# Mixture-of-experts routing: tokens scatter their rows to a region per expert, in three groups of batches, and blocks are loaded by register address

## The chip, the cores and the metric

The kernel runs on one core of a Trainium2 chip. The metric is device time in microseconds. One execution was recorded by the hardware profiler; all rows below are of that execution. Times in rows count from the start of its span.

## The reference

The input is x, 8 batches of 128 tokens with 128 features. There are four steps.

```
P   = sinkhorn(x, r, c)                       # 31 steps of u, v; a 128x128 plan per batch
x   = x + attention(P)                        # 16 heads of 8, softmax, output projection
h   = (w * c / norm) @ x                      # one 128x128 matrix per batch
xf  = layernorm(h) * ln_w + ln_b
e   = argmax(xf @ router)                     # one of 8 experts per token
s   = sigmoid(max(xf @ router))
y   = down[e] @ (silu(s xf @ gate[e]) * (s xf @ up[e]))     # hidden size 256
out = x + h + y + shared_down(silu(xf @ sh_gate) * (xf @ sh_up))
```

Each of the 1024 tokens goes to one expert. The kernel works them in 15 blocks (8 + 8 - 1) of 128 rows, each block of one expert; this is enough for any split of the tokens.

## The kernel before, in words

Each engine has a program of its own, and semaphores order them by hand. There are four stages.

1. Sinkhorn loop (16 to 103 us): 31 rounds of small matmuls on TensorE, with VectorE inverting and GpSimd testing for convergence. SyncE has issued all loads and a fill of the spare output rows (`zero_row`) ahead of it.
2. Attention loop (113 to about 172 us): 32 steps t, each of 4 heads of one batch (`G = 4` steps per batch). In a step TensorE makes scores (L658), transposes the exponentials (L669) and makes the weighted sums (L684); VectorE makes the row maximum (L916) and subtracts it (L923); ScalarE takes the exponential (L554) and copies the transposes out twice (L319); GpSimd makes the second half of a split in two 16-bit parts (L470). The work of a finished batch is strung into later steps by a lag: `due(t, 8)` gives the batch whose step this is. So go o9 (`merge`, L954), its division (L977), the transposes and products L725, L729, L737, and the copy to `h_sb` (L568) with `bn_stats` (L963).
3. Routing and shared expert (about 172 to 201 us). Layer norm goes by halves of 4 batches: `variances` (L930, L932), a root on ScalarE (L305), `normalize` (L940), transposes, `features` (L945), `logits` (L698). GpSimd adds `y_sb = x2 + h_sb` for all batches in one instruction (L475). Behind the second half's logits, VectorE finds the chosen expert for all 8 batches (L1001 to L1006), TensorE counts ranks (L748 to L753), VectorE makes a slot for each token (L1013 to L1024), and then turns the map around: 0/1 matrices (L1026 to L1037) and 8 matmuls (L763) give for each slot its token, as `gather_index` and `scatter_index`. Meanwhile SyncE stores the 1024 rows (128 features and the score) to `token_rows` in DRAM (L345). The shared expert (`shared(k, up)`, L708; `shared_hidden`, L995; down products L773) is placed between.
4. Blocks (from 201 us). For each block j GpSimd gathers 128 rows by an indirect DMA (L481), 10 blocks ahead (`AHEAD`); TensorE transposes them, VectorE scales them (`to_features`, L1067), gate, up and down products follow, ScalarE copies the result to `block_out` (L594), and GpSimd adds it to the output rows by an indirect DMA with an accumulate (L491). Between the first five of these scatters GpSimd issues the last five gathers:

```
for j in range(BLOCKS):
    pool.wait_ge(block_out_ready, j + 1)
    g.indirect_dma_start(out=out, ... scatter_index[:, j:j + 1] ..., compute_op=ALU.add)
    if j + AHEAD < BLOCKS:
        gather(j + AHEAD)
```

## Time and profile before

| | us |
|---|---|
| median of 3 runs | 247.65 (247.16 to 247.67) |
| the profiled execution: its own time | 246.65 |
| its span, first to last instruction | 244.9 |
| attention loop, last split on GpSimd ends | 172.15 |
| first gather starts on GpSimd | 194.69 |
| first block's rows scaled, start | 201.28 |
| first scatter starts | 207.47 |
| last scatter starts | 240.21 |

A row of the timeline has start, duration, engine, line, operation, its operands with partitions x elements, a count, and in brackets the idle time of the engine just before it with what ended it. PEld is the weight load of TensorE. "issue" is time in which the engine waited for nothing that the profile shows. A name ending in q is an engine's sequencer.

### The profile page before, as it was taken

What the parts mean: (1) busy time and instruction counts of PE and PEld (TensorE: products, weight loads), DVE (VectorE), ACT (ScalarE), POOL (GpSimd) and SP (SyncE); (2) the same over time, 40 slices, a digit from 0 to 9 for tenths busy, and PEclk for the clock granted to TensorE, in tenths of its full rate; (3) what the DMA queues carried; (4) which work ended last, traced back from release to release, by engine and by line L of the source; (5) the groups of instructions that cost most, each with busy time, mean ns of one, the idle gap of its engine ahead of it and who ended that gap; (6) DMA issues with size and microseconds to landing.
All of it is one profiled execution on the core that took longest, in us unless ns stands there. A gap on an engine that the chain in (4) does not pass through costs nothing.

```text
span 244.9 us, 7151 instructions
## 1 busy us (share of the span) xinstructions
PE 167.9 (69%) x2312; PEld 130.3 (53%) x2312; DVE 158.8 (65%) x553; ACT 103.6 (42%) x284; POOL 133.5 (55%) x280
## 2 busy tenths in 40 slices
PE   0116666566665666598999999994847889995700
PEld 0115555555555555474666666764535378984500
DVE  0586676666766667748999999996675955552100
ACT  4841000010000100149899999998332205563400
POOL 3263333333333333589598977666130177888884
PEclk9999999999999999999999999998555999999965
DMA  7995869200000000000000000000002044234333
GB/s 183 250 388 45 35 35 31 9 0 0 0 0 0 0 0 0 0 3 1 3 0 3 0 3 0 4 1 0 3 0 72 14 95 102 33 44 47 32 34 30
DMA packets 10526, 9.18 MB, mean 37 GB/s; under 512 B 1312, under 2 KB 10016, under 8 KB 10256
## 3 DMA queue, kind: packets, MB, share of 16 engines
q1 hardware_dynamic: 6832, 6.51, 15.2%
q0 software_dynamic: 2640, 1.98, 7.0%
q10 hardware_dynamic: 1040, 0.52, 0.8%
q8 instruction: 7, 0.11, 0.2%
q14 instruction: 7, 0.06, 0.1%
HBM read 6.97 MB, written 3.02 MB: 41 GB/s over the span
## 4 chain that ended last, share of the span: by engine, by line
PE 29%; issue 27%; POOL 23%; DVE 10%; POOLq 4%; ACT 2%; DMA 2%; SPq 1%; DVEq 0%; ACTq 0%
PE bank L658 10%; POOL out_dram L491 9%; PE bank L669 4%; POOL u_now L403 3%; POOL u_diff L407 3%; POOL u_diff L405 3%; POOL u_prev L412 2%; POOL block_rows L481 2%; PE bank L684 2%; DMA modT_sb<-modT_dram 2%; PE bank L634 2%; PE bank L708 1%; POOLq L401 1%; PE bank L773 1%; DVE shifted L923 1%
## 5 line engine op out<-in xcount | busy, mean ns | idle before, releaser
L470 POOL TENSOR_TENSOR probsT<-probsT 128x512 f16<-128x512 f32 x32 | 37.0, 1160 | 14.3 <-ACT probsT L319 14.2
L619 PE MATMUL bank<-inv,kr 128*128 128x1 bf16 (+1 forms) x744 | 24.8, 166 | 22.6 <-DVE inv L877 16.7
L525 ACT ACTIVATE moved_each<-bank 128x8 f32<-128x8 f32 x31 | 5.5, 178 | 76.1 <-PE bank L628 76.1
L619 PEld LDWEIGHTS bank<-inv,kr 128*128 128x128 bf16 x744 | 22.2, 104 | 25.2 <-DVE inv L877 19.2
L319 ACT ACTIVATE probsT<-bank 128x512 f16<-128x512 f32 x64 | 34.7, 604 | 0.0
L658 PE MATMUL bank<-kT_head,qT_group 128*128 128x512 f32 x64 | 34.0, 616 | 0.7 <-DVE shifted L923 0.7
L403 POOL TENSOR_TENSOR u_now<-r_sb,inv 128x8 f32<-128x8 f32 x31 | 7.2, 231 | 41.4 <-DVE inv L877 39.6
L491 POOL DMA_INDIRECT out_dram<-block_out,scatter_index x15 | 23.5, 1570 | 4.6 <-issue 4.6
L669 PEld LDWEIGHTS bank<-ident,probs 128*128 128x128 f32 x128 | 15.7, 141 | 18.0 <-ACT probs L554 9.1
L481 POOL DMA_INDIRECT block_rows<-token_rows_dram,gather_index x15 | 14.7, 980 | 18.3 <-DVE gather_index L1045 14.0
L619 PE MATMUL bank<-inv,kcT 128*128 128x1 bf16 (+1 forms) x744 | 24.2, 165 | 0.0
L880 DVE TENSOR_TENSOR inv<-inv 128x8 f32<-128x8 f32 x124 | 21.1, 170 | 4.3
L916 DVE TENSOR_REDUCE neg_max<-bank 128x4 f32<-128x512 f32 x32 | 21.9, 685 | 2.9 <-PE bank L658 2.7
L872 DVE TENSOR_TENSOR_SCAN sums<-bank,floor 128x32 f32<-128x32 f32 x62 | 13.8, 223 | 15.0 <-PE bank L619 15.0
L619 PEld LDWEIGHTS bank<-inv,kcT 128*128 128x128 bf16 x744 | 22.5, 104 | 0.5
L923 DVE TENSOR_TENSOR shifted<-bank,neg_max 128x512 f32<-128x512 f32 x32 | 21.9, 685 | 0.7
L554 ACT ACTIVATE probs<-shifted 128x512 f32<-128x512 f32 x32 | 20.6, 643 | 3.1 <-DVE shifted L923 3.0
L669 PE MATMUL bank<-ident,probs 128*128 128x128 f32 x128 | 19.3, 273 | 1.8 <-ACT probs L554 1.8
L628 PE MATMUL bank<-moved,ones_bf 128*128 128x8 bf16 x31 | 5.9, 189 | 16.3 <-POOL moved L411 16.3
L877 DVE RECIPROCAL inv<-sums 128x8 f32<-128x8 f32 x62 | 12.6, 204 | 2.1
L628 PEld LDWEIGHTS bank<-moved,ones_bf 128*128 128x128 bf16 x31 | 3.2, 105 | 18.9 <-POOL moved L411 18.9
L1075 DVE SCALAR_TENSOR_TENSOR hmid<-bank,block_rows,silu 128x256 f32<-128x256 f32 x15 | 7.3, 484 | 9.0 <-ACT silu L589 9.0
(191 smaller groups left out, 342.6 us busy)
## 6 DMA issues: line engine op xcount, KB each, us to landing
gu_sb<-gate_up_dram SPq DMA_DIRECT2D x1, 2304.0 KB, 10.1
down_sb<-down_dram SPq DMA_DIRECT2D x1, 1152.0 KB, 12.4
out_dram<-zero_row_dram SPq DMA_DIRECT2D x1, 960.0 KB, 37.8
token_rows_dram<-rows SPq DMA_DIRECT2D x2, 258.0 KB, 3.9
xT_sb<-xT_dram ACTq DMA_DIRECT2D x1, 512.0 KB, 5.0
x_sb<-x_dram SPq DMA_DIRECT2D x2, 256.0 KB, 4.6
out_dram<-y_sb SPq DMA_DIRECT2D x2, 256.0 KB, 2.5
block_rows<-token_rows_dram,gather_index POOLq DMA_INDIRECT x15, 3.1
```

The source lines that it names most:

```text
L319: nc.scalar.activation(copy, bank[2 + t % 2][:], ACT.Copy, scale=P_SCALE).then_inc(pt_ready, 1)
L403: g.tensor_tensor(u_now[:], r_sb[:], inv[:, 1, 0, :], ALU.mult).then_inc(u_taken, 1)
L470: g.tensor_tensor(probsT16[:, t % RING, 1], probsT[:, t % RING], probsT16[:, t % RING, 0], ALU.subtract).then_inc(split_done, 1)
L481: g.indirect_dma_start(out=block_rows[:, j, :], out_offset=None, in_=token_rows, in_offset=bass.IndirectOffsetOnAxis(gather_index[:, j:j + ...
L491: g.indirect_dma_start(out=out, out_offset=bass.IndirectOffsetOnAxis(scatter_index[:, j:j + 1], 0), in_=block_out[:, j, :], in_offset=None ...
L554: nc.scalar.activation(probs[:, t % 2], shifted[:, t % 2], ACT.Exp).then_inc(prob_done, 1)
L619: last = mm(out[:, COLS * b:COLS * b + PARTS - k], upper(matrix[:, k, b, :]), upper(inv[:, side, 0:PARTS - k, b:b + 1]).rearrange("p k b - ...
L658: mm(bank[t % 2][:], qT_group[:, q, b, :], kT_head[:, :, b, :], start=True, stop=True).then_inc(s_mm, 1)
L669: last = nc.tensor.transpose(bank[2 + t % 2][:, P * hh:P * hh + P], probs[:, t % 2, hh, :], ident[:])
L880: v.tensor_tensor(inv[:, side, k, :], inv[:, side, k - 1, :], upper(inv[:, side, k - 1, :]), ALU.subtract).then_inc(ready, 1)
L916: v.tensor_reduce(neg_max[:, t % 2], bank[t % 2][:].rearrange("p (h k) -> p h k", h=HG), AX.X, ALU.max, negate=True).then_inc(max_done, 1)
L923: v.tensor_tensor(shifted[:, t % 2], bank[t % 2][:].rearrange("p (h k) -> p h k", h=HG), neg_max[:, t % 2].unsqueeze(2).broadcast_to([P, H ...
```

## The change

The map from slots to tokens is no longer turned around. Each expert has a region of 8 blocks in a DRAM tensor `slot_rows` (67 blocks of 128 rows; a row is 130 words: features, score, and the row number of the output). A token's slot is its rank among the tokens of its expert plus the start of the region. GpSimd sends each batch's 128 rows to their slots by an indirect DMA without an accumulate (8 of them, in groups of 4, 3 and 1 batches). SyncE fills `slot_rows` with spare row numbers early (9 DMAs, 8576 rows of 520 bytes), later reads the 15 block starts into registers and loads each block by a plain DMA at a register's address. The scatter to the output takes its row numbers from the last column of the loaded block. Slots of the first four batches are found while the attention's last batches are finished; their variances, inverse roots (a power of -0.5) and normalized rows are made by GpSimd inside the attention loop, and the scores by two powers on GpSimd. `y_sb` is added on GpSimd batch by batch. `features` moves from VectorE to ScalarE. Products and transposes of a batch get shorter lags (9 and 11 steps in place of 10 and 12).

```diff
+GROUPS = ((0, 4), (4, 7), (7, 8))
+REGIONS = E * B + E - 1
...
-            for half in range(2):
-                sp.dma_start(token_rows[...], rows[:, bs, :]).then_inc(rows_stored, 16)
+            sp.wait_ge(fill_made, 2)
+            for e in range(E):
+                sp.dma_start(slot_rows[P * B * e:P * B * (e + 1), :]..., block_rows[:, e:e + 1, :].broadcast_to(...))
+            sp.dma_start(slot_rows[P * B * E:P * REGIONS, :]..., block_rows[:, E:BLOCKS, :])
+            sp.wait_ge(starts_ready, 1)
+            _, start_of = nc.values_load_multi_w_load_instructions(row_start[0:1, :], engines=[SP], ...)
+            sp.wait_ge(slots_filled, 16 * (E + 1))
+            sp.wait_ge(rows_stored, 16 * B)
+            def load(j):
+                sp.dma_start(block_rows[:, j, :], slot_rows[bass.ds(start_of[j], P), :]).then_inc(rows_in[j], 16)
+            for j in range(4): load(j)
+            store(0); store(1)
+            for j in range(4, BLOCKS): load(j)
...
 # GpSimd, start
+            g.memset(block_rows[:], 0.0).then_inc(fill_made, 1)
+            g.iota(block_rows[:, :, P + 1].bitcast(I32), pattern=[[P, BLOCKS]], base=B * P, channel_multiplier=1)
...
 # GpSimd, attention loop, step t
+                b = due(t, 15)     # b < 4 only
+                    g.tensor_scalar(var_eps[:, b:b + 1], mv[:, b, 1:2], LN_EPS, None, ALU.add)
+                    g.tensor_tensor(rstd[:, b:b + 1], var_eps[:, b:b + 1], minus_half[:], ALU.pow)
+                b = due(t, 16)     # b < 4 only
+                    g.tensor_scalar(rows[:, b, 0:P], h_sb[:, b, :], mv[:, b, 0:1], rstd[:, b:b + 1], subtract, mult)
+                b = due(t, 17)
+                    rest(b)        # y_sb[:, b] = x2[:, b] + h_sb[:, b]
...
-            g.tensor_tensor(y_sb[:], x2[:], h_sb[:], ALU.add).then_inc(rest_ready, 1)
-            pool.wait_ge(rows_stored, 32)
-            pool.wait_ge(gather_ready, 1)
-            for j in range(AHEAD): gather(j)
+            for b in range(HB, B - 1): rest(b)
+            pool.wait_ge(slots_filled, 16 * (E + 1))
+            for grp in range(3):
+                scores_of(grp)     # pow(1/e, best); + 1; pow(., -1): waits best_ready
+                scatter_rows(grp)  # waits normed[grp], slot_ready; one indirect DMA per batch
+            rest(LAST)
             pool.wait_ge(out_filled, 16 * 3)
             for j in range(BLOCKS):
                 pool.wait_ge(block_out_ready, j + 1)
-                g.indirect_dma_start(out=out, ... scatter_index[:, j:j + 1] ..., compute_op=ALU.add)
-                if j + AHEAD < BLOCKS:
-                    gather(j + AHEAD)
+                g.indirect_dma_start(out=out, ... block_rows[:, j, P + 1:P + 2].bitcast(U32) ..., compute_op=ALU.add)
...
 # TensorE behind step 31
+            norm_transposes(0, bank[0]); o_transpose(6); weighted(30); y_product(6); weighted(31); h_product(6)
+            logits(0); o_transpose(7); y_product(7)
+            known_ranks(0, ...); h_product(7); new_ranks(0, ...)
+            norm_transposes(1, bank[4]); logits(1); shared(0, 0)
+            norm_transposes(2, bank[5]); shared(0, 1); logits(2)
+            known_ranks(1, ...); new_ranks(1, ...); known_ranks(2, ...); counted(0..6)
+            shared(1, 0); counted(7); new_ranks(2, ...); shared(1, 1)
+            # shared(2, *), shared(3, *), down products, blocks as before
...
 # VectorE behind step 31
-            variances(1); normalize(1); features(1)
-            # choice for 8 batches, slots, reached, at_block, at_lane, gather_index, scatter_index
+            merge(6); denominators(6); divide(6); moments(5); residual(6)
+            merge(7); denominators(7); divide(7); moments(6); variances(1); top(0); residual(7); choice(0)
+            normalize(1); moments(7); variances(2); slots(0, ...); normalize(2)
+            top(1); choice(1); top(2); choice(2); slots(1, ...); shared_hidden(0); slots(2, ...)
+            # then ten small instructions on one partition: used, blocks, gaps, sums_to, end, passed,
+            # block_expert, skipped, skip, row_start; expert_index; then shared_hidden(1), (2), (3)
...
 # ScalarE behind step 31
+            evac(31); feature_copy(6); features(0); h_copy(5); h_copy(6); feature_copy(7)
+            root(1); h_copy(7); root(2); features(1); features(2)
```

## Rows read from the trace of the kernel before

**Rows 1.** The page: busy time by engine (part 1), chain that ended last (part 4).
```profile
PE 167.9 (69%) x2312; PEld 130.3 (53%) x2312; DVE 158.8 (65%) x553; ACT 103.6 (42%) x284; POOL 133.5 (55%) x280
...
PE 29%; issue 27%; POOL 23%; DVE 10%; POOLq 4%; ACT 2%; DMA 2%; SPq 1%; DVEq 0%; ACTq 0%
```

**Rows 2.** Timeline of the last stretch: start, duration, engine, line, operation, idle before it.
```profile
205.85 0.27 ACT L594 COPY block_out<-bank 128x128 f32<-128x128 f32 x1 [0.62 <-PE bank L820]
...
207.47 1.63 POOL L491 DMA_INDIRECT out_dram<-block_out,scatter_index  x1 [0.30 <-issue]
...
207.59 0.27 ACT L594 COPY block_out<-bank 128x128 f32<-128x128 f32 x1 [0.72 <-PE bank L820]
...
223.44 1.59 POOL L491 DMA_INDIRECT out_dram<-block_out,scatter_index  x1 [0.30 <-issue]
...
240.21 1.55 POOL L491 DMA_INDIRECT out_dram<-block_out,scatter_index  x1 [0.30 <-issue]
```

**Rows 3.** GpSimd's instructions by line and shape, whole span: busy us, mean ns.
```profile
L470 POOL TENSOR_TENSOR probsT<-probsT 128x512 f16<-128x512 f32 x32 | 37.0, 1160 | 14.3 <-ACT probsT L319 14.2
L491 POOL DMA_INDIRECT out_dram<-block_out,scatter_index x15 | 23.5, 1570 | 4.6 <-issue 4.6
L481 POOL DMA_INDIRECT block_rows<-token_rows_dram,gather_index x15 | 14.7, 980 | 18.3 <-DVE gather_index L1045 14.0 <-issue 4.0 <-ACT block_out L594 0.3
...
L405 POOL TENSOR_TENSOR u_diff<-u_now,u_prev 128x8 f32<-128x8 f32 x31 | 6.2, 202 | 2.4
...
L421 POOL TENSOR_TENSOR x_sb<-x_sb,bo_row 128x128 f32<-128x128 f32 x8 | 3.7, 459 | 0.6
```

**Rows 4.** Busy time of the engines in two stretches, granted clock, DMA share.
```profile
120.00:140.00 20.00, 20.00 (x184) 13.38 (x184) 18.51 (x34) 19.29 (x41) 17.41 (x17) 1.00 0.01 2
...
180.00:185.00 5.00, 2.41 (x10) 1.99 (x11) 2.81 (x7) 1.49 (x2) 0.68 (x1) 0.50 0.00 0
```

**Rows 5.** Timeline, in the attention loop and just behind it.
```profile
143.19 0.27 PEld L684 LDWEIGHTS bank<-v,probsT 128*128 128x128 f16 x8 [0.16 <-POOL probsT L470]
...
163.91 1.05 DVE L932 TENSOR_SCALAR mv<-mv 128x4 f32<-128x4 f32 x1
...
169.89 2.26 POOL L470 TENSOR_TENSOR probsT<-probsT 128x512 f16<-128x512 f32 x2 [0.75 <-ACT probsT L319]
...
178.33 2.35 POOL L475 TENSOR_TENSOR y_sb<-x,h_sb 128x1024 f32<-128x1024 f32 x1 [6.17 <-ACT h_sb L568]
...
179.03 1.68 DVE L932 TENSOR_SCALAR mv<-mv 128x4 f32<-128x4 f32 x1
```

**Rows 6.** Groups by line and shape between 168 and 202 us.
```profile
L708 PE MATMUL bank<-xfT,gu_sb 128*128 128x512 f32 x16 | 8.6, 686 | 0.2 <-DVE sh_hmid L995 0.2
...
L773 PE MATMUL bank<-down_sb,sh_hmid 128*128 128x128 f32 x32 | 3.7, 275 | 0.0
...
L698 PE MATMUL bank<-router_sb,xfT 128*128 128x8 f32 x16 | 3.6, 354 | 0.9 <-DVE xfT L945 0.9
...
L995 DVE TENSOR_TENSOR sh_hmid<-bank,sh_silu 128x512 f32<-128x512 f32 x4 | 2.7, 686 | 0.8 <-PE bank L708 0.8
...
L1017 DVE TENSOR_TENSOR sums_to<-blocks,upto 128x64 f32<-128x64 f32 x1 | 0.2, 224 | 0.0
```

**Rows 7.** DMA issues by line: KB each, median us from issue to landing.
```profile
down_sb<-down_dram SPq DMA_DIRECT2D x1, 1152.0 KB, 12.4
out_dram<-zero_row_dram SPq DMA_DIRECT2D x1, 960.0 KB, 37.8
token_rows_dram<-rows SPq DMA_DIRECT2D x2, 258.0 KB, 3.9
...
block_rows<-token_rows_dram,gather_index POOLq DMA_INDIRECT x15, 3.1
```

**Rows 8.** Timeline: first gather, and first scaling of a block's rows.
```profile
194.69 1.22 POOL L481 DMA_INDIRECT block_rows<-token_rows_dram,gather_index  x1 [14.01 <-DVE gather_index L1045]
...
201.28 0.72 DVE L1067 TENSOR_SCALAR rowsT<-bank,cols 128x128 f32<-128x128 f32 x2
```

More of the change, by code:

```diff
@@ L752, in _ @@
-            for b in range(B):
-                last = mm(bank[1][:, 0:E], ones_bf[:], one_hot[:, b, :], start=(b == 0), stop=(b == B - 1))
-            last.then_inc(rank_mm, 1)
+                    h_product(b)
+            pe.wait_ge(shift_done, B * G)
+            norm_transposes(0, bank[0])
+            o_transpose(6)
+            weighted(B * G - 2)
+            y_product(6)
+            weighted(B * G - 1)
+            h_product(6)
+            logits(0)
+            o_transpose(7)
+            y_product(7)
@@ L765, in _ @@
-            last.then_inc(map_mm, 1)
             for k in range(2, 2 * FC):
@@ L1048, in _ @@
-            v.tensor_tensor(scatter_index[:], token[:], taken[:], ALU.add).then_inc(scatter_ready, 1)
-            shared_hidden(1)
-            dve.wait_ge(dispatch_step, 1)
+            for t in range(B * G):
+                row_max(t)
+                b = due(t, 7)
+                if b is not None and b < LAST - 1:
+                    merge(b)
+                b = due(t, 8)
+                if b is not None:
+                    denominators(b)
+                b = due(t, 14)
+                if b is not None:
+                    moments(b)
+                b = due(t, 11)
+                if b is not None:
+                    residual(b)
+                shift(t)
+                b = due(t, 8)
+                if b is not None:
+                    divide(b)
@@ new lines, in _ @@
+            merge(6)
+            denominators(6)
+            divide(6)
+            moments(5)
+            residual(6)
+            merge(7)
+            denominators(7)
+            divide(7)
+            moments(6)
+            variances(1)
+            top(0)
+            residual(7)
+            choice(0)
+            normalize(1)
+            moments(7)
+            variances(2)
+            slots(0, bank[7][:, 0:HG * E])
+            normalize(2)
+            top(1)
+            choice(1)
@@ new lines, in _ @@
+            top(2)
+            choice(2)
+            slots(1, bank[7][:, HG * E:LAST * E])
+            shared_hidden(0)
+            slots(2, bank[6][:, 0:E])
+            done(v.tensor_tensor(used[:], bank[6][0:1, E:2 * E].unsqueeze(2).broadcast_to([1, E, B]),
+                                 fills[0:1, :].unsqueeze(1).broadcast_to([1, E, B]), ALU.is_gt))
+            done(v.tensor_reduce(blocks[:], used[:], AX.X, ALU.add))
+            v.tensor_scalar(gaps[:], blocks[:], -float(P), float(B * P), ALU.mult, ALU.add)
```

513 lines of the change are left out of this document (275 added, 238 removed).

## The prediction

> **What bounds the kernel now.** I read the page first, then the timeline from the end backwards, then groups and windows for prices. In the page the reader is to see that no engine is over 69% busy and that GpSimd holds 23% of the chain that ended last [rows 1]: stages have different limits, so each is read alone. The last stage is GpSimd's. From the first scatter, 207.47, to the last, 240.21, it does nothing but descriptors: 15 scatters and, between the first five, five gathers [rows 2]. A scatter costs 1.57 and a gather 0.98 on average, each with 0.3 of issue [rows 2, 3]. From 223.44 to 240.21 there are nine steps of 1.86. From 207.47 to 223.44 there are five pairs, 3.19 each. Behind the last scatter's start the span has 4.7 more (244.9 - 240.21). The block products are ready sooner: the first copy to `block_out` ends at 206.12, and GpSimd is then inside a gather.
>
> The attention loop is TensorE's: 20.00 of 20.00 us busy, GpSimd 17.4, VectorE 18.5 [rows 4]. The stretch between, 172 to 201 us, is a chain through small work, with TensorE at half its clock at 180 to 185 (0.50, which is 1.2 GHz; in the loop 1.00, 2.4 GHz) [rows 4].
>
> **Part 1: gathers leave GpSimd.** Five gathers leave the scatter stretch: 5 x (3.19 - 1.86) = 6.7. The gather that the first scatter waits behind goes too: 207.47 - 206.15 = 1.3. Blocks come every 1.74 (copies to `block_out` at 205.85 and 207.59 [rows 2]), faster than 1.86, so GpSimd stays the bound with 15 scatters. Sum 8.0, if the first block is ready when it was. This is the firmest term. The new gaps of SyncE's loads are hidden: block 4 is needed 7 us after block 0, and they land as the gather does, 3.1 us after issue [rows 7].
>
> **Part 2: when the first block can start.** Before, its scaling starts at 201.28 [rows 8], and the copy ends 4.84 later. The new start is the later of two chains.
>
> *End of attention.* The last splits end at 172.15 (169.89 + 2.26) [rows 5]. VectorE no longer does the variances there (1.05 [rows 5]) nor the merge of batch 6 (0.6) in the last round, but has one more small instruction and a wait per batch; I take 0.8 off: 171.35. GpSimd's new work in the loop is per batch a sum of at most 0.46 [rows 3], a normalization priced alike, and two small ones (0.2 each by L405 [rows 3], the power is of no row), about 1.3 in four steps. Its idle time there is (20 - 17.4)/20 x 6.9 = 0.9 per batch with the v parts counted in, more behind them. An extra instruction of 1.15 (a v part) stalled TensorE by 0.16 [rows 5], so the cost is 0 to 0.6 in all, and I take it as in the 0.8.
>
> *Slots.* From 171.35, at half clock: weighted sum, merge, reciprocal and division of batch 7 with the moments and residual of batch 6 between, 2.2; logits of four batches ahead of its transpose, 8 x 0.23 = 1.8 less what lies beside VectorE, then the transpose 0.5: 174.5. Copy, product, residual: 176.1. Choice of group 0, two small instructions at 0.25 with the gap [rows 6]: 176.6. Normalization of three batches, moments and variance of batch 7: 178.4. Two instructions for the slots: first slots at 179.0. Group 1: its features wait for the last root (178.6) and end at 179.2, logits 6 x 0.23 give 180.6. Then comes a shared product pair with batch 7's transpose between, 2 x 1.7 at half clock (0.43 a matmul at full, 0.86 at half, 0.69 the mean of 16 mixed ones is 0.54 each by 8.6/16 [rows 6]): 184.0. Logits of batch 7, five small instructions: 185.8; slots of group 1 at 186.3, of group 2, behind one `shared_hidden` of 0.69 [rows 6], at 187.5.
>
> *Chain A, rows.* No row shows a scatter without an accumulate. It lies between the gather, 0.95 + 0.3 = 1.25, and the accumulating one, 1.86 [rows 3]. I take 1.25: what the two DMAs share with the gather is the plain copy of rows of the same length. Four from 179.05: 184.0. The three score instructions, 0.27 each: hidden, 184.8 < 186.3. Three more: 190.1. Scores of batch 7, 0.8, and its scatter from 190.9. It lands 3.1 (gather, [rows 7]) to 4.7 (end of the span) later: 194.0 to 195.6. SyncE's register loads lie ahead of this. A block load lands about 2.7 to 3.1 later: rows at 197 to 198.5, I take 197.8. At 1.86 per scatter it is 179.05 + 7.4 + 0.8 + 5.6 + 0.8 + 4.7 + 2.7 = 201.0.
>
> *Chain B, shared expert.* TensorE has rank matmuls until 186.9, three shared products of 0.86: 189.5. VectorE's ten small instructions from 187.5, at 0.26: 190.2; expert index and `shared_hidden(1)`: 191.15. Then the last shared pair 1.7, and 32 down products at 0.115 = 3.7 [rows 6]: 196.6; base sum 0.69: 197.3. The wait for GpSimd's last sum (192.7) is over by then.
>
> Both give 197.8, so 3.4 earlier. What falls away on the way is VectorE's turning of the map: the first gather could start at 194.69 only [rows 8].
>
> **Costs I put at nothing.** The memset and iota at the start lie in GpSimd's wait for its inputs, which would otherwise be idle; without that cover about 2 us. SyncE's nine fills have 8576 rows. Bounds of their pace: the zero fill ran from about 19.5 (7.1 + 12.4, `down_sb`) to 45.4 (7.6 + 37.8), 1920 rows in 25.9, 74 rows/us; the stores of 2 x 512 rows took 3.9 each [rows 7], some 230 rows/us. The fill ends between 83 and 161, needed at 179: hidden by the Sinkhorn and attention stages, which use no DMA (share 0.01 [rows 4]). Below 64 rows/us it would be late. SyncE's stores of `y_sb` go behind four loads: about 2 us later, and the first output scatter waits for them, done at about 203, just in time.
>
> **A rule weighed against this.** While GpSimd's sum of 2.35 ran (178.33 to 180.68), VectorE's 128x4 addition took 1.68 and ended with it; small ones take 0.22 [rows 5, 6]. The Trainium skill, SBUF — State Buffer, section Who interferes with whom, says that the two engines share a port pair under an exclusive lock, and that the later one blocks. The trace agrees with 1.68. The change takes this 2.35 away but puts four sums and four normalizations beside VectorE. The first gather took 1.22, the next ones 0.95, and small VectorE work lay beside it [rows 3, 8]. The same page says that descriptor generation on GpSimd is blocked by VectorE's 2-port modes: by it, eight scatters beside VectorE's many small instructions would each pay like the first gather, which is the second rival.
>
> **The sum.** Last scatter: first block ready 197.8 + 4.84 = 202.6, scatter at 202.9 with a little wait for the stores, + 14 x 1.86 = 228.9, + 4.7 = 233.6. Against 244.9: -11.3 = -3.4 - 1.3 - 6.7 (0.1 rounding). On the profiled execution's own 246.65 that is 235.4. It lies 1.0 below the median of the runs shown, 247.65; so the forecast is 236.4.
>
> **Rivals.**
> 1. *The front gains nothing* (power or lock stalls in the loop, TensorE stays at 1.2 GHz longer): only part 1 is left, 247.65 - 8.0 = 239.7. For it: chains of waits seldom shorten as planned. Against: 1.7 at 179 and the map's turning are surely gone.
> 2. *Scatters of rows are dear.* At 1.86 chain A gives 201.0 in place of 197.8, + 3.2: 239.6. At 1.22 + 0.3 = 1.52 (a gather beside VectorE) it is 8 x 0.27 = + 2.2: 238.6. For it: the only scatters seen cost 1.57. Against: these accumulate.
> 3. *The clock stays high.* Shared products lie earlier and TensorE idles less; with 0.86 for 1.7 twice and cheaper logits, some 2 us: 234.4. Chain A then holds back half.
> 4. *Slower: the power on GpSimd.* It has no row; nearest are 0.2 (L405) and 1.16 (L470), with larger work in it [rows 3]. With p more per power than 0.2: 4 p in the loop, less 1; 2 p ahead of group 0's scatter, less 3.6 of cover; 2 p in group 1, less 1.5; 2 p in group 2. The gain of 11.3 is eaten at 10 p - 6.1 = 11.3, p = 1.7. At p = 2.5 it is 236.4 + 18.9 = 255.
> 5. *The fill is late*, under 64 rows/us: at 60, ends 188, scatters wait 9 us, 245.
>
> **How the numbers follow.** Forecast 0.56 (own range 235 to 238), rival 1 0.14, rival 2 0.16, rival 3 0.06, rival 4 0.06, rival 5 0.02. The range reaches to 234.2 (rival 3) and 241.0 (rivals 1 and 2, with a microsecond of both together); outside it remain rivals 4, 5 and bits of the others. A measurement of this kernel can tell 0.2% from no change: faster 0.93 (all but rival 4, and of it and 5 a little), same 0.01, slower 0.06.
>
> **What would show it.** GpSimd's steps of 1.86 without gaps from the first scatter to the last, 15 of them, start near 202.9 of the span. Row scatters of about 0.95 in groups near 179, 186.4 and 191. The last split near 171.4. Powers under 0.4. SyncE's fill landed before 165. TensorE's half clock until about 184. The prediction would be wrong if a power took over 1 us, if row scatters took 1.5, if the first output scatter waited for SyncE's stores by more than a microsecond, or if blocks came slower than 1.86 because loads on SyncE are late.

## The result and the profile after

The kernel after the change takes 237.43 us (median of 4 runs, 237.19 to 238.16), beside 247.66 (247.16 to 247.86, 4 runs) for the kernel before. The ratio is 0.9595 with a 95% interval of 0.9569 to 0.9620, so it is 10.2 us faster. The forecast was 236.4, its range 234.2 to 241.0. The profiled execution took 237.53, its span is 235.8; the forecast for these two was 235.4 and 233.6.

The page's first part (busy time) and fourth part (the chain that ended last), as in [rows 1]:

```profile
PE 169.2 (72%) x2318; PEld 129.9 (55%) x2318; DVE 152.5 (65%) x540; ACT 103.8 (44%) x285; POOL 141.1 (60%) x303
...
PE 36%; issue 27%; POOL 21%; POOLq 4%; DMA 4%; DVE 3%; ACT 2%; SPq 1%; DVEq 0%; ACTq 0%
```

GpSimd is busy for 7.6 us longer than before and yet the kernel is faster. VectorE's share of the chain went from 10% to 3%, as the map is no longer turned around, and TensorE's from 29% to 36%. GpSimd's timeline from the first scatter of rows to the last scatter to the output, which answers to [rows 2] (columns as there):

```profile
180.10 1.28 POOL L521 DMA_INDIRECT slot_rows_dram<-rows,slot  x1 [1.89 <-DVE slot L1111]
181.67 0.96 POOL L521 DMA_INDIRECT slot_rows_dram<-rows,slot  x1 [0.30 <-issue]
...
185.19 0.88 POOL L508 TENSOR_TENSOR score<-inv_e,best 128x3 f32<-128x3 f32 x1
186.16 0.24 POOL L510 TENSOR_SCALAR score<-score 128x3 f32<-128x3 f32 x1
186.49 0.88 POOL L512 TENSOR_TENSOR rows<-score,minus_one 128x3 f32<-128x3 f32 x1
187.66 1.10 POOL L521 DMA_INDIRECT slot_rows_dram<-rows,slot  x1 [0.29 <-POOL rows L512]
...
192.29 0.57 POOL L512 TENSOR_TENSOR rows<-score,minus_one 128x1 f32<-128x1 f32 x1
193.15 1.08 POOL L521 DMA_INDIRECT slot_rows_dram<-rows,slot  x1 [0.29 <-POOL rows L512]
...
205.38 1.64 POOL L535 DMA_INDIRECT out_dram<-block_out,block_rows  x1 [10.65 <-ACT block_out L662]
...
231.36 1.54 POOL L535 DMA_INDIRECT out_dram<-block_out,block_rows  x1 [0.30 <-issue]
```

Three things are to be seen. The last stage is what was forecast: 14 steps from 205.38 to 231.36, 25.98 us or 1.856 each, with only the 0.3 of issue between them. The scatters of rows cost 0.96 to 1.28; the 1.28 is the first one, beside which VectorE stood idle (179.60 to 181.12). The powers of the scores do not cost 0.27 but 0.88 for three columns and 0.57 for one, and they stand between the scatters. GpSimd's groups by shape, which answer to [rows 3]:

```profile
L535 POOL DMA_INDIRECT out_dram<-block_out,block_rows x15 | 23.3, 1550 | 14.9 <-ACT block_out L662 11.3 <-issue 3.7
L521 POOL DMA_INDIRECT slot_rows_dram<-rows,slot x8 | 8.3, 1032 | 4.0 <-DVE slot L1111 1.9 <-issue 1.5 <-POOL rows L512 0.6
...
L497 POOL TENSOR_SCALAR rows<-h_sb,mv,rstd 128x128 f32<-128x128 f32 x4 | 3.2, 805 | 0.0
...
L493 POOL TENSOR_TENSOR rstd<-var_eps,minus_half 128x1 f32<-128x1 f32 x4 | 2.3, 570 | 0.3
```

Then the timeline of TensorE from its last shared products to the first rows of a block, and VectorE's first scaling, which answers to [rows 8]:

```profile
192.14 3.73 PE L893 MATMUL bank<-down_sb,sh_hmid 128*128 128x128 f32 x32
197.73 0.33 PE L907 MATMUL bank<-ident,block_rows 128*128 128x128 f32 x1 [1.86 <-DMA block_rows<-slot_rows_dram]
...
198.10 0.41 DVE L1186 TENSOR_SCALAR rowsT<-bank,cols 128x128 f32<-128x128 f32 x1 [1.50 <-PE bank L907]
```

And windows, as in [rows 4] (columns: PE, PEld, DVE, ACT, POOL busy, granted clock of TensorE, DMA share, GB/s):

```profile
180.00:182.00 2.00, 2.00 (x8) 1.48 (x8) 0.74 (x5) 0.00 (x0) 1.60 (x2) 0.50 0.04 15
...
196.00:197.00 1.00, 0.00 (x0) 0.00 (x0) 0.60 (x1) 0.00 (x0) 0.00 (x0) 1.00 0.07 16
...
200.00:201.00 1.00, 1.00 (x5) 0.82 (x4) 0.80 (x2) 0.00 (x0) 0.00 (x0) 0.50 1.02 256
201.00:202.00 1.00, 1.00 (x5) 0.71 (x4) 0.00 (x0) 0.47 (x1) 0.00 (x0) 0.50 0.81 163
202.00:203.00 1.00, 1.00 (x5) 0.91 (x4) 0.84 (x2) 0.38 (x1) 0.00 (x0) 0.59 0.57 134
203.00:204.00 1.00, 1.00 (x8) 0.87 (x8) 0.30 (x2) 0.47 (x1) 0.00 (x0) 1.00 0.41 96
```

TensorE waits 1.86 us for the first block's rows, and then its granted clock is 0.50 (1.2 GHz) from 200 to past 202, just when the first block is on the path. From the first scaling to the first output scatter it takes 7.28 us. ScalarE's first copy to `block_out` lies between:

```profile
204.33 0.27 ACT L662 COPY block_out<-bank 128x128 f32<-128x128 f32 x1 [0.62 <-PE bank L938]
```

It ends 6.50 after the first scaling, where the kernel before took 4.84, and the scatter starts 0.78 behind its end.

### The profile page after: what moved, and what is told of

Same layout as the page of the kernel before. It is cut to its first block, busy times and chain, and to the rows that moved or that the text cites. A ratio compares the mean times of both kernels' runs of the same rounds, so it can differ in the third digit from the quotient of the medians.

```text
span 235.8 us, 7234 instructions
## 1 busy us (share of the span) xinstructions
PE 169.2 (72%) x2318; PEld 129.9 (55%) x2318; DVE 152.5 (65%) x540; ACT 103.8 (44%) x285; POOL 141.1 (60%) x303
## 3 DMA queue, kind: packets, MB, share of 16 engines
q0 software_dynamic: 2416, 1.52, 5.4%
## 4 chain that ended last, share of the span: by engine, by line
PE 36%; issue 27%; POOL 21%; POOLq 4%; DMA 4%; DVE 3%; ACT 2%; SPq 1%; DVEq 0%; ACTq 0%
PE bank L726 11%; POOL out_dram L535 5%; PE bank L737 5%; POOL u_now L411 3%; POOL u_diff L415 3%; POOL u_diff L413 3%; POOL u_prev L420 3%; PE bank L752 2%; PE bank L915 2%; PE bank L919 2%; DMA modT_sb<-modT_dram 2%; PE bank L938 2%; PE bank L702 2%; POOLq L409 2%; PE bank L830 2%
## 5 line engine op out<-in xcount | busy, mean ns | idle before, releaser
L535 POOL DMA_INDIRECT out_dram<-block_out,block_rows x15 | 23.3, 1550 | 14.9 <-ACT block_out L662 11.3
L752 PE MATMUL bank<-v,probsT 128*128 128x27 bf16 x256 | 11.5, 178 | 1.1 <-POOL probsT L486 1.1
```

The lines of the kernel that those rows point to most:

```text
L535: g.indirect_dma_start(out=out, out_offset=bass.IndirectOffsetOnAxis(block_rows[:, j, P + 1:P + 2].bitcast(U32), 0), in_=block_out[:, j, : ...
L752: last = mm(bank[4 + 3 * (b % 2)][:, o:o + PARTS * (HD + 1)], probsT16[:, t % RING, k, P * hh:P * hh + P], upper(v9[:, :, b, h, :]), start ...
```

## The experiments

All runs were timed beside the kernel before. Runs 1 to 4, 5 to 8 and 9 to 11 were timed together, and the kernel before took 247.67, 247.88 and 247.64 us beside them, so the ratios can be set side by side. The last two columns are read from each run's one profiled execution. The fourth is the time from the first split of the attention loop to the first output scatter; the start of that loop wanders by 1.3 us from run to run (see the last section).

| run | us | ratio to the kernel before, 95% | first split to first output scatter | first scaling to first output scatter |
|---|---|---|---|---|
| the kernel after | 237.43 | 0.9595 (0.9569 to 0.9620) | 85.30 | 7.28 |
| 1 products without use ahead of block 0 | 235.62 | 0.9507 (0.9489 to 0.9526) | 84.67 | 5.63 |
| 2 scores of groups 1, 2 off GpSimd | 234.68 | 0.9468 (0.9443 to 0.9494) | 82.45 | 5.61 |
| 3 four sums out of the loop | 237.63 | 0.9602 (0.9579 to 0.9626) | 87.19 | 8.27 |
| 4 before, with plain loads for gathers | 240.04 | 0.9699 (0.9681 to 0.9717) | 88.24 | 5.77 |
| 5 score powers made multiplications | 234.54 | 0.9468 (0.9447 to 0.9489) | 82.89 | 5.70 |
| 6 root powers made multiplications | 236.18 | 0.9533 (0.9508 to 0.9559) | 85.19 | 6.91 |
| 7 run 2, second shared product first | 233.70 | 0.9429 (0.9408 to 0.9451) | 81.61 | 5.69 |
| 8 run 7, four sums last | 233.44 | 0.9416 (0.9395 to 0.9437) | 81.63 | 5.65 |
| 9 run 7, ranks ahead of shared pairs | 234.63 | 0.9459 (0.9442 to 0.9477) | 82.35 | 5.78 |
| 10 run 9, products without use in the waits | 232.03 | 0.9364 (0.9346 to 0.9382) | 80.40 | 5.73 |
| 11 after, with the products of run 10 | 238.03 | 0.9606 (0.9593 to 0.9619) | 87.09 | 8.10 |

**Run 1: does the clock cost the first block its time?**

```diff
+            for _ in range(2):      # TensorE, behind the down products
+                mm(bank[3][:], gu_sb[:, E, 0:P], xfT[:, 0:HB, :], start=True, stop=True)
             for s in range(BLOCKS + 3):
```

> The changed kernel with two added matmuls (128x512, results unused, 1.7 us together) between the shared expert's down products and the first block. Theory: TensorE idles 1.86 us there (195.87 to 197.73), its granted clock falls to 0.50 from about 199.5 to 202.7, and the first block is 2.4 us late for it. Then the clock stays at 1.00 and the first output scatter starts near 203.0 in place of 205.4: 235.0 us, against 237.4 of the changed kernel. Rival: the clock falls for another reason (the thin stretch 170 to 180, or its own time course): 0.50 in the first blocks again, 237.4. Second rival: scatters then wait for SyncE's stores, and only half is won: 236.2.

Measured 235.62. GpSimd's first output scatter:

```profile
203.43 1.64 POOL L535 DMA_INDIRECT out_dram<-block_out,block_rows  x1 [9.01 <-ACT block_out L662]
```

ScalarE's copy ahead of it:

```profile
202.38 0.27 ACT L662 COPY block_out<-bank 128x128 f32<-128x128 f32 x1 [0.62 <-PE bank L940]
```

The windows that answer to those above:

```profile
196.00:197.00 1.00, 1.00 (x3) 0.38 (x2) 0.66 (x1) 0.00 (x0) 0.00 (x0) 1.00 0.26 67
...
200.00:201.00 1.00, 1.00 (x8) 0.87 (x7) 0.83 (x4) 0.75 (x2) 0.00 (x0) 1.00 1.02 221
201.00:202.00 1.00, 1.00 (x9) 0.87 (x8) 0.59 (x3) 0.58 (x2) 0.00 (x0) 1.00 0.67 149
```

TensorE does 8 instructions in 200 to 201 where it did 5, and the stretch from the first scaling on is 1.65 shorter. The copy ends 4.85 after the first scaling, as in the kernel before (4.84), and not 6.50. So 1.65 us of this stretch are the clock's; my theory had 2.4. The Trainium skill, TensorE: Matmul & The Clock Gate, section Part 1, says that the clock follows how busy TensorE has been, and that half rate is where it falls back to; this run agrees with that: 0.50 became 1.00 with work in the wait.

**Run 2: what do the powers on GpSimd cost?**

```diff
+            def score_silu(grp):     # ScalarE
+                nc.scalar.activation(score[:, b0:b1], best[:, b0:b1], ACT.Silu).then_inc(score_act, 1)
+            def scores_dve(grp):     # VectorE: silu(b) / b is the sigmoid
+                done(v.reciprocal(inv_best[:, b0:b1], best[:, b0:b1]))
+                v.tensor_tensor(rows[:, b0:b1, P], score[:, b0:b1], inv_best[:, b0:b1], ALU.mult)
-                scores_of(grp)       # GpSimd: group 0 only, ahead of the loop over groups
```

> The changed kernel with the scores of groups 1 and 2 made off GpSimd: ScalarE takes silu(best), VectorE multiplies by the reciprocal of best, which is the sigmoid. Theory: the powers on GpSimd (0.88 for three columns, 0.57 for one) stand between the row scatters and delay the last of them by about 2.5 us (0.9 in group 1, 1.6 in group 2). Without them the last row scatter starts near 190.7 in place of 193.15, rows arrive near 195.4, the first scaling then waits for the base sum (196.6) alone: start 1.5 earlier, and TensorE does not idle, so the clock stays: 2.4 more. 233.5 us. Rival: VectorE and the shared expert set the start anyway and the clock falls as before: 236 to 237.4.

Measured 234.68, 2.75 below the kernel after by the medians; the forecast was 233.5. GpSimd's first scatter of group 1 and its last of rows:

```profile
187.02 0.96 POOL L527 DMA_INDIRECT slot_rows_dram<-rows,slot  x1 [2.08 <-DVE slot L1131]
...
190.80 0.96 POOL L527 DMA_INDIRECT slot_rows_dram<-rows,slot  x1 [0.30 <-issue]
```

The last row scatter starts at 190.80, 2.35 earlier than after (2.13 if both are counted from the end of the loop) and 0.1 from the 190.9 of the prediction. A second gain follows: the rows come while TensorE is still busy, so the clock stays at 1.00 and the first block takes 5.61 in place of 7.28. The two do not add up to the 3.9 that was forecast: the last row scatter is 2.35 earlier but the first scaling only 1.45, since the shared expert's chain now ends last, with its base sum at 196.04 to 196.73.

**Run 3: what do GpSimd's sums in the loop cost?**

```diff
-                b = due(t, 17)
-                if b is not None:
-                    rest(b)
...
                 scores_of(grp)
+                if grp == 0:
+                    for b in range(HB):
+                        rest(b)
```

> The changed kernel with the four sums y_sb = x2 + h_sb of batches 0 to 3 moved from inside the attention loop to behind the scores of group 0, where GpSimd waits for the slots (178.2 to 180.1). Theory: GpSimd's added work in the loop (each four steps 0.23 + 0.57 + 0.81 + 0.51) makes the last splits late (172.99 where 171.35 was forecast); taking 0.51 of it per batch out gives back 0.5 to 0.9 at the last split, and so 236.6 us. Rival: the lateness comes from VectorE or ScalarE, and nothing moves at the last split: 237.4, or the sums now delay the row scatters and it is 237.8.

Measured 237.63, no gain; the profiled execution took 238.51. TensorE's first transpose of a block's rows:

```profile
197.54 0.47 PE L906 MATMUL bank<-ident,block_rows 128*128 128x128 f32 x1 [2.38 <-DMA block_rows<-slot_rows_dram]
```

GpSimd's first output scatter:

```profile
206.32 1.64 POOL L534 DMA_INDIRECT out_dram<-block_out,block_rows  x1 [11.73 <-ACT block_out L661]
```

The loop is 0.3 shorter (52.60 for 52.91) and ended 1.26 earlier in this execution, but the first slots end at 178.97 beside 179.12, so GpSimd's chain of scatters and powers starts only 0.15 earlier. TensorE has its shared work done 0.7 earlier, waits 2.38 for the rows, and the first block takes 8.27.

**Run 4: how much of the gain is the gathers alone?** In the kernel before, each gather became a load of 128 consecutive rows by SyncE; the routing of rows to blocks is left out:

```diff
-            for j in range(AHEAD): gather(j)
...
-                if j + AHEAD < BLOCKS: gather(j + AHEAD)
+                sp.dma_start(block_rows[:, j, :], token_rows[P * k:P * k + P, :]).then_inc(rows_in[j], 16)
```

> The kernel before with its 15 gathers on GpSimd replaced by plain loads on SyncE of 128 consecutive rows of the token rows (rows of wrong tokens: the routing of rows to blocks is left out, the work per block is the same). All else is as before. Theory: gathers in the scatter stretch cost 8.0 us (6.7 between the scatters, 1.3 ahead of the first); the first block starts as before at 201.3: 239.7 us, first scatter at 206.2, steps of 1.86. Rival: the stretch has a second bound close behind (landing of accumulates, block supply), and it gives 4 to 6 us: 242 to 244. Rival: the clock falls here too, as TensorE has to wait: 241 to 242.

Measured 240.04, 7.6 below the kernel before; the forecast's term was 8.0. First and last output scatter:

```profile
207.89 1.79 POOL L494 DMA_INDIRECT out_dram<-block_out,scatter_index  x1 [26.37 <-ACT block_out L595]
...
234.15 1.55 POOL L494 DMA_INDIRECT out_dram<-block_out,scatter_index  x1 [0.30 <-issue]
```

Fourteen steps take 26.26, 1.876 each, 6.48 less than before (32.74), where 6.7 was forecast. Ahead of the first scatter 1.3 was forecast and 0.42 came (6.19 to 5.77 from the first scaling): the gather is gone, but the scatter starts 0.93 behind the end of its copy (206.96), which no gather now hides. The last 0.5 lies behind the last scatter's start (4.7 before, 4.15 here); no forecast had it, and its cause is not shown. The first scatter is at 207.89 and not at the forecast 206.2 also because this execution's loop began 0.85 later.

Three quarters of the change's 10.2 us are this part; the other 2.6 are what the front gains. No run takes the front apart: the shorter lags, the groups of 4, 3 and 1 batches and the layer norm on GpSimd are in every run from 1 to 3 and 5 to 11.

**Run 5: is it the power, or any small instruction on GpSimd?**

```diff
-                g.tensor_tensor(score[:, b0:b1], inv_e[:, 0:n], best[:, b0:b1], ALU.pow)
+                g.tensor_tensor(score[:, b0:b1], inv_e[:, 0:n], best[:, b0:b1], ALU.mult)
```
(and the same for the second power)

> Left out of the computation: the scores; the six powers that make them on GpSimd are multiplications of the same operands, so the routed rows are weighted by another number; slots and blocks are the same. Theory (it is the power that is dear, about 0.4 us plus 0.16 per column, and not a small instruction on GpSimd as such): the six instructions fall to 0.2 to 0.3 each. Group 1's scores end before its slots at 186.4, so its three row scatters start at about 187.1, and three instructions of 0.8 in all stand ahead of the last one: it starts at 191.9, in place of 193.15. Rows are at TensorE 1.25 earlier, and TensorE idles less ahead of them, so its clock may stay at 2.4 GHz as in the run with the dummy products: 236.2 if it does not, 234.5 if it does. Rival (any small instruction that waits for the one ahead of it costs GpSimd 0.5 to 1.1): the six stay above 0.5, the last row scatter at 193 and the time at 237.4.

Measured 234.54, the forecast of the case with the clock kept. GpSimd's timeline:

```profile
184.96 0.21 POOL L508 TENSOR_TENSOR score<-inv_e,best 128x3 f32<-128x3 f32 x1
...
186.63 1.07 POOL L521 DMA_INDIRECT slot_rows_dram<-rows,slot  x1 [0.85 <-DVE slot L1111]
...
191.58 1.09 POOL L521 DMA_INDIRECT slot_rows_dram<-rows,slot  x1 [0.54 <-POOL rows L512]
```

The same operands in the same place take 0.21 as a multiplication and 0.88 as a power, so the price is the power's. The last row scatter starts 1.57 earlier, TensorE waits 0.86 for its first rows in place of 1.86, and the clock stays at 1.00.

**Run 6: the same for the inverse roots in the loop.** Line 493's `ALU.pow` became `ALU.mult`.

> Left out of the computation: the inverse roots of the first four batches; the four powers on GpSimd inside the attention loop are multiplications, so these rows have another scale and may go to other experts. Theory (the power costs 0.57, a multiplication about 0.2, and the loop hides most of it): GpSimd has 4 x 0.37 = 1.5 less in the loop; the run with the sums moved out had 2.0 less and its loop was 0.3 shorter, so 0.2 here, and the start of the first block decides what is left: 237.2, between 236.8 and 237.6. Rival (the power holds back the splits, and with them TensorE, at full price): the loop is 1.5 shorter, the time 235.9.

Measured 236.18. The loop, first split to last, is 52.70 for 52.91, the 0.2 that was forecast: the powers in the loop are hidden. The time is 1.25 below the kernel after where 0.2 was forecast, and outside the forecast's 236.8 to 237.6. In the profiled run the loop began 0.85 earlier and the first block took 0.37 less; only the 0.2 can be put down to the edit. What the rest of the 1.25 is stays open, since this loop's start wanders by as much.

**Run 7: the second shared product ahead of the ten small instructions.** It builds on run 2:

```diff
             scores_dve(2)
+            shared_hidden(1)
             done(v.tensor_tensor(used[:], ...))
...
-            for k in range(1, 2 * FC):
+            for k in range(2, 2 * FC):
                 shared_hidden(k)
```

> The run with the scores of groups 1 and 2 off GpSimd, and the second product of the shared expert moved on VectorE ahead of the ten small instructions that count the blocks. There TensorE waited 1.31 us for it (190.48), its down products ended at 196.0 and the second base sum held the first scaling back to 196.65, though the first rows were transposed from 195.84 on. Theory: the base sums end by 195.7, the scaling starts as soon as the rows are transposed, 196.1 to 196.2: 0.5 earlier than 196.65, time 234.2. Rival: TensorE now idles for 1.0 us ahead of the rows and its clock falls to 1.2 GHz for the first block, as in the kernel after the change: first scaling to first output scatter 6.5 to 7.3 in place of 5.6, time 235.0 to 235.8.

Measured 233.70, the forecast was 234.2. VectorE's first scaling:

```profile
195.41 0.41 DVE L1209 TENSOR_SCALAR rowsT<-bank,cols 128x128 f32<-128x128 f32 x1 [0.43 <-PE bank L921]
```

TensorE's first transpose:

```profile
195.04 0.33 PE L921 MATMUL bank<-ident,block_rows 128*128 128x128 f32 x1 [0.79 <-DMA block_rows<-slot_rows_dram]
```

The scaling moved by 1.24 and not by 0.5: in run 2 the transpose at 195.84 had not been waiting for rows, as I had read it, but stood behind the down products on TensorE. TensorE waits 0.79 here and keeps its clock, so the rival falls.

**Run 8: the sums of run 3, put where GpSimd has time.** Run 7 with `rest(b)` of batches 0 to 3 behind the last row scatter.

> The same as the run beside it (second shared product ahead of the block counts), and the sums of x2 and h of batches 0 to 3 moved on GpSimd from the attention loop to behind the last row scatter, where it has nothing else to do for 10 us. Theory: the loop is 0.3 shorter as in the run with the sums behind group 0's scores, and here nothing waits for them before the base sum (4 x 0.47 from 192.2 end at 194.1): all that follows is 0.3 earlier, 233.9. Rival: the chain behind the loop is set by other waits or the clock falls, as it did there: no better than the run beside it.

Measured 233.44, beside 233.70, with intervals that overlap: not told apart. The loop is 0.34 shorter (52.63 for 52.97), yet the first slots end at 178.82 beside 178.93.

**Run 9: ranks of group 1 and logits of batch 7 ahead of the shared pairs.** It builds on run 7:

```diff
             norm_transposes(2, bank[5])
+            shared(0, 0)
             known_ranks(1, ...); new_ranks(1, ...)
+            logits(2)
             known_ranks(2, ...); counted(0..6)
+            shared(0, 1)             # was ahead of logits(2)
             counted(LAST); new_ranks(2, ...)
+            shared(1, 0)             # was ahead of counted(LAST)
             shared(1, 1)
```
(and on VectorE `slots(1)` ahead of `top(2)`, `to_features(0)` between the base sums)

> The run with the second shared product ahead of the block counts, with TensorE's order behind the loop changed: the first pair of shared products (180.74 to 184.4 there, at 1.2 GHz) stood ahead of the ranks of group 1 and the logits of batch 7; now ranks of group 1 come behind one of them, and logits, counts and ranks of batch 7 ahead of the pairs that follow; VectorE's order likewise, and the first rows are scaled between the two base sums. Theory (slots of group 1 at 186.0 are late because of the order on TensorE, and with the powers gone GpSimd waits for them from 185.0 on): slots of group 1 at about 183, so group 1's scatters follow group 0's without a wait, 185.3 in place of 186.8, and the last row scatter starts at 189.1 in place of 190.6. TensorE's work stays, so its down products still end at about 194.2 and the first transposes stand behind them: the first scaling 194.7 in place of 195.4. Time 233.0. Rival 1 (TensorE's own chain is not the bound, rows are): 232.2. Rival 2 (the shared expert is moved back by what the ranks gain, and TensorE idles longer ahead of the ranks): 233.7 or more.

Measured 234.63, 0.9 above run 7 by the medians, though the intervals of the two ratios just overlap (from 0.9442 and up to 0.9451); the forecast was 233.0. The first scatter of group 1 on GpSimd:

```profile
185.37 0.96 POOL L527 DMA_INDIRECT slot_rows_dram<-rows,slot  x1 [0.30 <-issue]
```

The window of TensorE's shared products:

```profile
186.00:190.00 4.00, 4.00 (x7) 1.72 (x8) 1.77 (x7) 0.60 (x1) 3.09 (x4) 0.64 0.15 50
```

TensorE's wait for the rows of block 4:

```profile
202.23 0.33 PE L921 MATMUL bank<-ident,block_rows 128*128 128x128 f32 x1 [1.02 <-DMA block_rows<-slot_rows_dram]
```

The rows go out as forecast (eight scatters in a row, the last at 189.17), but the traces show rival 2: TensorE is still at 0.64 of its clock on average in 186 to 190, where run 7 had 1.00, its down products end at 196.31 (194.25 in run 7), and VectorE's counts, behind a shared product that waits, put the block starts off to 192.3. SyncE's loads begin at 194.19 though the rows were stored, and block 4, loaded behind the two stores of `y_sb`, comes late.

**Runs 10 and 11: hold the clock through the routing.** Run 9, and the kernel after, with six products without use:

```diff
+            def dummy(n):
+                for _ in range(n):
+                    mm(bank[2][:], gu_sb[:, E, 0:P], gu_sb[:, 0, 0:2 * FF], start=True, stop=True)
...
+            dummy(1)
             weighted(B * G - 1)
+            dummy(1)
             h_product(6); logits(0); o_transpose(7)
+            dummy(1)
             y_product(7); known_ranks(0, ...)
+            dummy(1)
             h_product(7); new_ranks(0, ...); norm_transposes(1, ...)
+            dummy(2)
             logits(1)
```

> The run with the changed order, and six 128x512 products without use in TensorE's waits from the last weighted sum to the logits of group 1 (one each ahead of the last weighted sum, of h's product of batch 6, of y's and of h's product of batch 7, two ahead of the logits of group 1). Theory (the clock of 1.2 GHz from 174 to 184.4 is set by the waits in 171 to 174, where TensorE was busy 0.65, 0.46 and 0.84 of a microsecond each): the clock stays at 2.4 GHz, four shared products take 0.43 in place of 0.93 and the small ones half, so that down products and slots come 1.5 to 2 earlier: time 231.5. Rival (a dummy of 0.43 delays what waits behind it wherever the wait is shorter, and at 1.2 GHz each costs 0.86): the clock falls anyway and the time is 1 to 3 us longer than without them, 234 to 236.

> The kernel after the change with the same six products without use, and nothing else. It prices the clock of 1.2 GHz in the stretch of routing alone (the rival of the prediction in which the clock stays high, about 2 us). Theory: the clock stays at 2.4 GHz from 174 to 184; the first row scatter starts 0.8 to 1.2 earlier than 180.1 and, as GpSimd's scatters and powers follow one another from there on, the last as well; the blocks' own clock falls as before in the wait for the rows: time 236.4. Rival: the clock falls, the products without use take 0.86 each: 238.5 to 240.

In both the clock is 1.00 in every window from 168 to 190. Run 10 takes 232.03, the fastest kernel of this study, 5.4 below the kernel after and 15.6 below the one before. Run 11 takes 238.03, 1.6 above its forecast of 236.4, 3.6 above the time of the prediction's third rival, and not faster than the kernel after. TensorE's wait for the first rows in run 10:

```profile
193.62 0.33 PE L931 MATMUL bank<-ident,block_rows 128*128 128x128 f32 x1 [0.76 <-DMA block_rows<-slot_rows_dram]
```

A window of the first block's time there:

```profile
196.00:197.00 1.00, 1.00 (x8) 0.82 (x7) 0.83 (x3) 0.52 (x2) 0.00 (x0) 1.00 0.96 259
```

The same wait in run 11:

```profile
197.34 0.96 PE L917 MATMUL bank<-ident,block_rows 128*128 128x128 f32 x2 [3.98 <-DMA block_rows<-slot_rows_dram]
```

And the window there:

```profile
200.00:201.00 1.00, 1.00 (x5) 0.71 (x4) 0.40 (x1) 0.14 (x1) 0.00 (x0) 0.50 0.92 212
```

The first and the last scatter of rows in run 11:

```profile
179.59 1.28 POOL L521 DMA_INDIRECT slot_rows_dram<-rows,slot  x1 [1.88 <-DVE slot L1121]
...
192.67 1.09 POOL L521 DMA_INDIRECT slot_rows_dram<-rows,slot  x1 [0.29 <-POOL rows L512]
```

In run 11 the down products end at 193.36 (195.87 in the kernel after), but the first row scatter starts only 0.5 earlier than after, and the last one 13.08 behind it. That distance is 13.05 to 13.08 in all five kernels with six powers on GpSimd (after and runs 1, 3, 6, 11), although the slots of group 1 end at 186.45 after and at 183.70 in run 11: from the first scatter on, GpSimd's own work is the bound. TensorE waits 3.98, its clock falls, and the first block takes 8.10. So the clock of the routing is worth nothing while the rows come last, and 2.6 us once they do not (run 9 to run 10). Run 10 has the same wait as run 7, 0.76, and keeps its clock.

## Why the prediction was right in its sum, and which of its steps failed

| step (us of the span) | forecast | profile after |
|---|---|---|
| last split ends | 171.35 | 172.99 |
| first slots | 179.0 | 179.12 |
| first row scatter starts | 179.05 | 180.10 |
| last row scatter starts | 190.9 | 193.15 |
| first scaling | 197.8 | 198.10 |
| first output scatter starts | 202.9 | 205.38 |
| span | 233.6 | 235.8 |

**Part 1 held for the stretch, not for the step ahead of it.** The stretch of 15 scatters, 26.04 forecast, took 25.98, and run 4 has 7.6 for the whole part where 8.0 was forecast. Inside that, 6.48 stood against 6.7, but 0.42 against the 1.3 of the gather ahead of the first scatter; 0.5 behind the last scatter, in no forecast, made most of it good, which is luck. In the kernel after, what lies behind the last scatter's start was 4.44, not 4.7.

**End of attention.** GpSimd's normalization took 0.81, where "priced alike" with the sum gave 0.46 at most; the power had no row and took 0.57. The loop, counted from its own first split, went from 53.35 to 52.91: 0.44 shorter, not 0.8. Runs 3 and 6 price the new work in it at 0.3 for four sums and 0.2 for four powers. The split ended later still because the loop began 1.28 later, which no step of mine had.

**Slots.** They came on time, though the last split was 1.6 late: the forecast gave 7.65 from the last split to the slots, at half clock, and it took 6.13, since the clock fell only behind the logits of group 0 (1.00 in 174 to 175, 0.50 from 176). TensorE's logits of group 0 in the kernel after:

```profile
174.01 0.96 PE L791 MATMUL bank<-router_sb,xfT 128*128 128x8 f32 x8
```

The same in run 1:

```profile
172.81 1.72 PE L791 MATMUL bank<-router_sb,xfT 128*128 128x8 f32 x8
```

Where the loop ended at 171.69 (run 1) the clock had fallen to 0.50 by 173 and the logits took 1.72; where it ended at 172.99 they still ran at 1.00. So the first slots end at 178.80 and 179.12: of the 1.3 between the two loops 0.3 is left, and the logits alone account for 0.76. VectorE's last step of the slots in the kernel after:

```profile
178.93 0.19 DVE L1111 TENSOR_REDUCE slot<-place 128x4 uint32<-128x32 f32 x1
```

Over the six runs 1, 3, 5, 6, 7 and 8, whose loops end from 171.69 to 172.46, the first slots end from 178.49 to 178.97, in no order of the loops. I had counted a gain in the loop in full.

**Chain A, rows.** The scatter's price was right: 0.96 and 0.3 make 1.26, for 1.25. Two other terms failed. The power was taken at 0.27 an instruction and costs 1.04 for four columns, 0.88 for three and 0.57 for one; group 1's scores end at 187.37, 0.9 behind their slots, and the three instructions ahead of the last scatter take 1.56 and not 0.8. Run 5 and run 2 are the proof: 1.57 and 2.35 earlier without the powers. The prediction named a power of over 1 us as a sign that it would be wrong; the two of four columns took 1.04 and 1.13, and that cost nothing only because GpSimd was waiting for the slots there. And an indirect DMA whose wait has just been met starts about 1.0 later (slots 179.12, scatter 180.10); the first gather of the kernel before [rows 8] has the same, with `gather_index` done at 193.78, 0.9 ahead of it, and I did not use it. Against this stood a term that was too long by 1.95: from the last row scatter's start to the first scaling I had 6.9, and it took 4.95, since the scatter had landed 2.5 after its start and the first block load 1.9 after its issue (195.87 to 197.73). So 2.25 too late and 1.95 too early gave 198.10 for 197.8; this agreement is luck.

**Chain B, shared expert.** Forecast for the base sum's end 197.3, found 196.60. (The prediction says that both chains give 197.8; it works out 197.3 here and says nothing of the other 0.5.) The chain was early and did not bind after the change; it binds in run 2.

**First block: the step that failed most.** The prediction had 5.1 from the first scaling to the first output scatter: 4.84 to the end of the copy, and 0.3 more. The 4.84 was carried over from the kernel before, where TensorE had worked up to that point. Here the shared expert's chain ended 1.5 ahead of the rows', TensorE waited 1.86, and the block ran at 1.2 GHz: 6.50 to the end of the copy. Runs 1, 2, 5, 7 and 10, at the full clock, have 4.83 to 4.95, so the clock's share is 1.65. The other 0.5 comes from the 0.3 between the end of the copy and the scatter: in each of these runs, and after, the scatter starts 0.77 to 0.78 behind the end of the copy, and 0.93 in run 4. It is the same start of an indirect DMA behind a wait just met as in chain A.

**From the span to the median.** The forecast span was 2.2 short and the forecast median 1.0, because I had added the 1.0 by which the profile before lay under its median. The profile after lies 0.1 above its own. So the median came 1.2 nearer than the span by an offset that the kernel after does not have, and this is luck too. Of the 2.2, 1.65 are the clock's and 0.5 the start of the first output scatter.

**The rivals.** Run 4 against the kernel after (240.04 and 237.43) shows that the front did gain, against rival 1. Rival 2 had scatters at 1.52 to 1.86, and they are at 1.26. Its 1.52 rested on the first gather's 1.22 beside VectorE, but the first scatter of rows took 1.28 with VectorE idle, and the one at 190.33 took 0.96 while VectorE made shared products (189.53 to 190.80). The Trainium skill, SBUF — State Buffer, section Who interferes with whom, has GpSimd's descriptor generation wait for VectorE's 2-port modes, and names `tensor_tensor`, which the shared products are, as one that did not hold it up; the trace agrees with the second by the 0.96, and no run here tests the first on a scatter. The 128x4 addition that took 1.68 beside the large sum [rows 5] takes 0.17 after (128x3, at 175.21). Rival 4's cause was real at p = 0.4 to 0.9 above 0.2, under the 1.7 that it needed. Rival 3 was wrong as to its worth: run 11 has the clock, and no gain, since GpSimd's powers held the rows back. The fill of rival 5 was over by about 68, ahead even of my lower bound of 83, and the Sinkhorn loop beside it ended within 0.03 of the one before.

## What to carry to other kernels

Where two chains meet at TensorE, making one of them shorter makes TensorE wait, and what follows may then run at half its clock: the worth of an edit is to be read where the chains meet, and a few products without use in the wait (run 1: 1.8 us) or the other chain's own shortening (run 2: 2.75) decides it. Price an operation that no row shows by its kind and not by its size: on GpSimd the same small shape took 0.21 as a multiplication and 0.88 as a power. A price from one stage holds in the next only if the engine comes to it in the same state. And an issue that follows others without a wait (0.3 here) does not give the price of one that has to wait first (0.8 to 1.0).

## What the runs showed of the hardware

- A power on GpSimd: 0.57 us for 128x1, 0.88 for 128x3, 1.03 to 1.17 for 128x4, which is some 0.4 and 0.16 for each column; a multiplication or a sum with a constant there 0.19 to 0.25.
- An indirect DMA of 128 rows of 520 bytes without an accumulate occupies GpSimd for 0.96, one of rows of 512 bytes with an accumulate for 1.55, with 0.3 between two; behind a wait that has just been met 0.8 to 1.0 passes before it starts (slots 179.12 to 180.10 after, slots 186.01 to 186.81 in run 7, copy 204.60 to 205.38 after). The first scatter of rows takes 1.27 to 1.28 in every run that has them. Their rows landed 2.3 to 2.9 after their starts. A load of 65 KB at a register's address by SyncE landed in 2.1 as a median, 1.8 at the least (the gather in 3.1 [rows 7]). The Trainium skill, DMA: Bandwidth & Descriptors, section Specifications, has a first byte at about 0.6 us for DMAs of SyncE and 1 us for those of GpSimd; the trace agrees in the direction, with 1.0 for the whole difference.
- TensorE's clock, by its wait for the first block's rows: after waits of 0.76, 0.79, 0.85 and 0.86 it stayed at 1.00 (runs 10, 7, 8, 5); after 1.86, 2.14, 2.38 and 3.98 it fell to 0.50 (after, runs 6, 3, 11).
- The first projections behind the Sinkhorn loop (128x512) differ from run to run although the granted clock is 1.00. In the kernel before:

```profile
108.00 1.09 PE L641 MATMUL bank<-planT,wqT_sb 128*128 128x512 f32 x2
```

In the kernel after:

```profile
108.01 1.93 PE L709 MATMUL bank<-planT,wqT_sb 128*128 128x512 f32 x2
109.74 1.48 PE L710 MATMUL bank<-planT,wkT_sb 128*128 128x512 f32 x2
```

  Runs 1 and 3 have 1.10 and 1.14 for the first pair, run 4, whose code is that of before up to here, 1.72. So it comes without the change too; whether the change adds to it, and the cause, stay open.
